# Decoder layer on eight cores: inverse roots as exp(-ln/2), scores from fp16 parts, two weight chunks rounded by GpSimd, new orders of work

## What was changed

Inverse roots become a logarithm and an exponential with scale -0.5 on ScalarE, in a table set that also serves the softmax; the reciprocals on VectorE fall away. Context keys, sequence keys and queries are kept as a high and a low fp16 part, keys scaled by 16, and a scores unit is three fp16 products in place of one fp32 product. Down weights (chunks 4 and 5) are rounded whole, in SBUF: magnitudes on ScalarE, floor on VectorE, both subtractions on GpSimd. The four lists and the order of the loads are new; fillers keep their number.

```diff
+BY_DVE = 4
+KSCALE = 16.0
+INVERSE_ROOTS = "natural_log_exp_and_others"
...
+            def inverse_root(v, src, scale, bias, logged, done):
+                act.activation(v, src, ACT.Ln, scale=scale, bias=bias).then_inc(S[logged], 1)
+                logs[logged] = logs.get(logged, 0) + 1
+                act.wait_ge(S[logged], logs[logged])
+                act.activation(v, v, ACT.Exp, scale=-0.5).then_inc(S[done], 1)
...
                 elif what == "ln_root":
-                    act.activation(var, var, ACT.Sqrt, bias=ln_eps).then_inc(S["ln_root"], 1)
+                    inverse_root(var, var, 1.0, ln_eps, "ln_log", "ln_root")
...
             def ln_invert(i):
                 dve.wait_ge(S["ln_root"], i + 1)
-                step(dve.reciprocal(mean_var[:, i % 2, 1:2], mean_var[:, i % 2, 1:2]), "ln_inv")
...
+                if what == "k_low":
+                    dve.wait_ge(S["k_ctx_out"], i + 1)
+                    dve.scalar_tensor_tensor(out=k_ctx_t[:, 1, i], in0=ps[:, k_bank[i]], scalar=wk_scale, in1=k_ctx_t[:, 0, i],
+                                             op0=ALU.mult, op1=ALU.subtract).then_inc(S["k_low"], 1)
+                elif what == "q_low":
+                    dve.wait_ge(S["q_t_out"], i + 1)
+                    cols = slice(i * W, (i + 1) * W)
+                    dve.tensor_tensor(q_pair[:, 1, cols], ps[:, 4 + i], q_pair[:, 0, cols], ALU.subtract).then_inc(S["q_low"], 1)
...
+                elif what == "k_seq_low":
+                    pool.wait_ge(S["k_seq_high"], i + 1)
+                    g = slice(2 * i, 2 * i + 2)
+                    pool.tensor_tensor(k_seq_pair[:, 1, g], k_seq_t[:, g], k_seq_pair[:, 0, g], ALU.subtract).then_inc(S["k_seq_low"], 1)
...
+                elif what == "pool_add":
+                    pool.wait_ge(S["mx_floored"], i - BY_DVE + 1)
+                    pool.tensor_tensor(ffn[:, i], mx_mag[:, i - BY_DVE], ffn[:, i], ALU.subtract)\
+                        .then_inc(S["pool_added"], 1)
+                elif what == "pool_round":
+                    pool.wait_ge(S["pool_added"], i - BY_DVE + 1)
+                    pool.wait_ge(S["mx_back_done"], i - 1)
+                    pool.tensor_tensor(mx_q[:, i % 2], mx_mag[:, i - BY_DVE], ffn[:, i], ALU.subtract).then_inc(S["pool_rounded"], 1)
...
+                elif what == "mx_floor":
+                    dve.wait_ge(S["pool_abs_done"], i - BY_DVE + 1)
+                    dve.tensor_scalar(mx_mag[:, i - BY_DVE], mx_mag[:, i - BY_DVE], 1.5 * ROUND, None, ALU.max).then_inc(S["mx_floored"], 1)
...
-                    last = pe.matmul(scores, keys, q_t[:, g * GW:(g + 1) * GW], start=True, stop=(kt != CT))
+                    for x, y in ((0, 0), (0, 1), (1, 0)):
+                        last = pe.matmul(scores, keys[:, x], q_pair[:, y, g * GW:(g + 1) * GW], start=(x == y), stop=(x == 1 and kt != CT))
...
 ACT_ORDER, the end:
-    ("xq", 1), ("silu", 0), ("down_turn", 0), ("down_turn", 1), ("iq", 0), ("iq", 1), ("iq", 2), ("iq", 3), ("ln_root", 3), ("root_table", 1),
+    ("xq", 1), ("silu", 0), ("root_table", 0), ("down_turn", 0), ("down_turn", 1), ("iq", 0), ("iq", 1), ("iq", 2), ("iq", 3), ("ln_root", 3),
 DVE_ORDER, the end:
-    ("halves", 0), ("mx_add", 10), ("mx_round", 10), ("mid_norm", 0), ("centre", 0), ("quant_x", 0), ("mx_add", 11), ("mx_round", 11), ("mx_clip", 5),
-    ("gate", 0), ("fin", 0),
+    ("drain", 4), ("mx_clip", 4), ("mx_turn", 3), ("mid_norm", 0), ("centre", 0), ("quant_x", 0), ("mx_clip", 5), ("gate", 0), ("fin", 0),
```

More of the change, by code:

```diff
@@ L57 @@
[L57 to L64, removed]
@@ L65 @@
-    ("warm", 1), ("xq", 0), ("gate", 0), ("warm", 3), ("down_turn", 1), ("residual", 0), ("iq", 0), ("iq", 1), ("iq", 2), ("down", 0), ("iq", 3),
-    ("down", 1), ("down", 2), ("down", 3),
+    ("residual_in", 0), ("cumsum", 0), ("residual_in", 1), ("k_ctx", 0), ("k_ctx", 1), ("spec_turn", 0), ("k_ctx", 2), ("attn_out", 0),
+    ("spec_turn", 1), ("k_ctx", 3), ("attn_out", 1), ("x1_turn", 0), ("v_ctx", 0), ("q_project", 0), ("x1_turn", 1), ("v_ctx", 1), ("q_project", 1),
+    ("k_seq", 0), ("q_turn", 0), ("v_ctx", 2), ("k_sums", 0), ("v_ctx", 3), ("k_select", 0), ("k_seq", 1), ("v_seq", 0), ("v_seq", 1), ("scores", 0),
@@ new lines @@
+    ("k_sums", 1), ("scores", 1), ("scores", 2), ("k_select", 1), ("q_turn", 1), ("scores", 3), ("scores", 4), ("products", 0), ("products", 1),
+    ("scores", 5), ("products", 2), ("scores", 6), ("scores", 7), ("products", 3), ("scores", 8), ("products", 4), ("scores", 9), ("products", 5),
+    ("scores", 10), ("products", 6), ("scores", 11), ("products", 7), ("scores", 12), ("products", 8), ("scores", 13), ("scores", 14),
+    ("products", 9), ("products", 10), ("o_turn", 0), ("scores", 15), ("products", 11), ("scores", 16), ("products", 12), ("scores", 17),
@@ new lines @@
+    ("products", 13), ("scores", 18), ("scores", 19), ("scores", 20), ("products", 14), ("products", 15), ("products", 16), ("products", 17),
+    ("o_turn", 1), ("scores", 21), ("products", 18), ("heads", 0), ("o_turn", 2), ("products_b", 18), ("products", 19), ("scores", 22),
+    ("products", 20), ("scores", 23), ("products_b", 19), ("heads", 1), ("products", 21), ("products", 22), ("products_b", 20), ("products", 23),
+    ("heads", 2), ("products_b", 21), ("o_turn", 3), ("products_b", 22), ("products_b", 23), ("heads", 3), ("o_turn", 4), ("fold", 0), ("heads", 4),
@@ L67 @@
+    ("warm", 1), ("xq", 0), ("down_turn", 0), ("gate", 0), ("warm", 3), ("down_turn", 1), ("residual", 0), ("iq", 0), ("iq", 1), ("iq", 2),
+    ("down", 0), ("iq", 3), ("down", 1), ("down", 2), ("down", 3),
 ]
 ACT_ORDER = [
-    ("features", 0), ("square", 0), ("square", 1), ("high", 0), ("root", 0), ("features", 1), ("root", 1), ("high", 1), ("m_out", 0), ("high", 2),
-    ("square", 2), ("high", 3), ("root", 2), ("square", 3), ("high", 4), ("root", 3), ("k_ctx", 0), ("k_ctx", 1), ("spec_turn", 0), ("k_ctx", 2),
@@ L71 @@
[L71 to L74, removed]
@@ L75 @@
-    ("exp", 8), ("exp", 9), ("mx_abs", 5), ("exp", 10), ("exp", 11), ("exp", 12), ("exp", 13), ("exp", 14), ("exp", 15), ("mx_abs", 6), ("o_turn", 0),
-    ("exp", 16), ("mx_abs", 7), ("exp", 17), ("mx_abs", 8), ("exp", 18), ("exp", 19), ("exp", 20), ("exp", 21), ("o_turn", 1), ("exp", 22),
-    ("mx_abs", 9), ("exp", 23), ("o_turn", 2), ("o_turn", 3), ("mx_abs", 10), ("o_turn", 4), ("ln_root", 2), ("mx_abs", 11), ("silu_table", 0),
-    ("xq", 1), ("silu", 0), ("down_turn", 0), ("down_turn", 1), ("iq", 0), ("iq", 1), ("iq", 2), ("iq", 3), ("ln_root", 3), ("root_table", 1),
+    ("features", 0), ("square", 0), ("square", 1), ("k_scale", 0), ("high", 0), ("root", 0), ("features", 1), ("root", 1), ("high", 1), ("m_out", 0),
@@ new lines @@
+    ("square", 2), ("square", 3), ("high", 2), ("root", 2), ("high", 3), ("root", 3), ("high", 4), ("k_ctx", 0), ("spec_turn", 0), ("k_ctx", 1),
+    ("k_ctx", 2), ("spec_turn", 1), ("ln_root", 0), ("x1_turn", 0), ("ln_root", 1), ("q_sq", 0), ("x1_turn", 1), ("k_ctx", 3), ("v_ctx", 0),
+    ("q_root", 0), ("mx_abs", 0), ("v_ctx", 1), ("k_seq", 0), ("v_ctx", 2), ("q_turn", 0), ("k_sums", 0), ("q_sq", 1), ("mx_abs", 1), ("v_ctx", 3),
+    ("k_root", 0), ("k_seq", 1), ("mx_abs", 2), ("q_root", 1), ("k_seq_high", 0), ("v_seq", 0), ("v_seq", 1), ("k_sums", 1), ("exp", 0), ("exp", 1),
@@ new lines @@
+    ("exp", 2), ("exp", 3), ("k_root", 1), ("mx_abs", 3), ("exp", 4), ("exp", 5), ("exp", 6), ("exp", 7), ("q_turn", 1), ("k_seq_high", 1),
+    ("exp", 8), ("exp", 9), ("exp", 10), ("exp", 11), ("mx_abs", 4), ("pool_abs", 4), ("exp", 12), ("exp", 13), ("exp", 14), ("mx_abs", 5),
+    ("exp", 15), ("exp", 16), ("exp", 17), ("exp", 18), ("o_turn", 0), ("mx_abs", 6), ("exp", 19), ("o_turn", 1), ("exp", 20), ("exp", 21),
+    ("mx_abs", 7), ("o_turn", 2), ("pool_abs", 5), ("exp", 22), ("exp", 23), ("o_turn", 3), ("o_turn", 4), ("ln_root", 2), ("silu_table", 0),
@@ L79 @@
+    ("xq", 1), ("silu", 0), ("root_table", 0), ("down_turn", 0), ("down_turn", 1), ("iq", 0), ("iq", 1), ("iq", 2), ("iq", 3), ("ln_root", 3),
 ]
 DVE_ORDER = [
-    ("tables", 0), ("norm_sum", 0), ("norm_sum", 1), ("unit", 0), ("unit", 1), ("low", 2), ("norm_sum", 2), ("low", 3), ("unit", 2), ("norm_sum", 3),
-    ("product", 0), ("low", 4), ("mx_scale", 0), ("unit", 3), ("product", 1), ("stats", 0), ("mx_add", 0), ("mx_round", 0), ("scale", 0),
-    ("stats", 1), ("scale", 1), ("mx_add", 1), ("k_inv", 0), ("mx_round", 1), ("mx_scale", 1), ("mx_clip", 0), ("q_rope", 0), ("q_scale", 0),
@@ L84 @@
[L84 to L87, removed]
@@ L88 @@
-    ("halves", 0), ("mx_add", 10), ("mx_round", 10), ("mid_norm", 0), ("centre", 0), ("quant_x", 0), ("mx_add", 11), ("mx_round", 11), ("mx_clip", 5),
-    ("gate", 0), ("fin", 0),
+    ("tables", 0), ("norm_sum", 0), ("norm_sum", 1), ("unit", 0), ("key_bias", 0), ("unit", 1), ("norm_sum", 2), ("norm_sum", 3), ("low", 2),
```

(111 more changed lines are left out.)

19 lines of the change are left out of this document (4 added, 15 removed).

## The program it belongs to

```python
# 1: mixing by FFT, 16 heads of 16
qf, kvf = l2_normalize(fft(x @ W_q.T)), l2_normalize(fft(x @ W_kv.T))
x = layernorm(x + real(ifft(qf * cumsum(kvf, axis=1))) @ W_o.T)
# 2: attention over 512 context rows and the causal 256, 16 heads of 128, 4 key/value heads
q, k = rope(rms_norm(x @ wq, q_norm_w)), rope(rms_norm(x @ wk, k_norm_w))
k_ctx = rms_norm(ctx @ wk_ctx, k_norm_w)
probs = softmax(q @ concat(k_ctx, k).T / sqrt(128) + mask)
x = layernorm(x + (probs @ concat(ctx @ wv_ctx, x @ wv)) @ wo)
# 3: gated MLP of width 1024; activations and weights rounded in blocks of 32 to a shared power of two
gate, up = mx_linear(x, w_gate), mx_linear(x, w_up)
x = layernorm(x + mx_linear(silu(gate) * up, w_down))
```

## Where the time went without the edit

| | before |
|---|---|
| time, median of 3 runs | 89.95 us (89.42 to 92.03) |
| time of the profiled execution | 89.65 us |
| its span (slowest core; others from 86.1) | 87.7 us |
| TensorE busy | 80.3 us, 92% |
| VectorE busy | 65.2 us, 74% |
| ScalarE busy | 54.3 us, 62% |
| GpSimd busy | 31.0 us, 35% |
| chain that ended last | TensorE 70%, DMA 10%, VectorE 8%, ScalarE 4% |
| granted TensorE clock | 0.995 of full speed on this core |

### Profiler output for the unedited kernel

The page is one execution under the profiler, slowest core; times in us unless marked ns, Lnnn a source line. Parts: engine busy times, 40 slices in busy tenths (PEclk is TensorE's granted clock), DMA queues, the critical chain, the costliest instruction groups (busy, mean ns, idle before and its releaser), DMA issues.

```text
span 87.7 us, 1733 instructions; the slowest of 8 cores (86.1 to 87.7 us)
## 1 busy us (share of the span) xinstructions
PE 80.3 (92%) x587; PEld 58.1 (66%) x587; DVE 65.2 (74%) x158; ACT 54.3 (62%) x126; POOL 31.0 (35%) x28
## 2 busy tenths in 40 slices
PE   5998896999999999999999999999999999889920
PEld 5995745844553735824588989989699557658510
DVE  0000636899996789999996999999697778999641
ACT  0602419886579644859888978574767273761880
POOL 2000008200170000099995696695470160026000
PEclk9999999999999999999999999999999999999997
DMA  0899899999999999997100000000000000000001
GB/s 0 179 285 209 279 347 269 273 377 398 297 269 328 352 346 358 359 301 258 54 0 0 0 0 0 7 0 0 0 0 0 0 0 7 0 0 0 7 0 30
DMA packets 4183, 12.26 MB, mean 140 GB/s; under 512 B 720, under 2 KB 1360, under 8 KB 3920
## 3 DMA queue, kind: packets, MB, share of 16 engines
q1 hardware_dynamic: 3744, 11.83, 42.3%
q10 hardware_dynamic: 432, 0.33, 1.9%
HBM read 12.09 MB, written 0.07 MB: 139 GB/s over the span
## 4 chain that ended last, share of the span: by engine, by line
PE 70%; DMA 10%; DVE 8%; ACT 4%; SPq 3%; issue 2%; ACTq 0%
PE ps L886 12%; PE ps L866 12%; PE ps L715 12%; DMA ctx_t<-in_ctx_t 10%; PE ps L808 4%; PE ps L816 4%; PE ps L825 4%; PE ps L917 3%; SPq L271 3%; PE ps L787 2%; PE ps L920 2%; PE ps L767 2%; PE ps L838 2%; PE ps L894 2%; ACT L376 1%
## 5 line engine op out<-in xcount | busy, mean ns | idle before, releaser
L333 POOL TENSOR_TENSOR mx_s<-mx_q,mx_blocks 128x1024 bf16<-128x1024 bf16 x6 | 11.5, 1912 | 15.2 <-DVE mx_q L662 15.2
L326 POOL TENSOR_TENSOR ffn<-ffn,mx_blocks 128x1024 f32<-128x1024 f32 x6 | 11.4, 1914 | 9.6 <-DVE mx_blocks L645 9.5
L437 ACT ACTIVATE probs<-ps,small 128x256 f32<-128x256 f32 x24 | 12.5, 564 | 3.6 <-PE ps L866 3.3
L886 PE MATMUL ps<-values,probs 128*128 128x129 f32 x96 | 13.2, 275 | 0.0
L886 PEld LDWEIGHTS ps<-values,probs 128*128 128x128 f32 x96 | 12.7, 191 | 0.8
L724 PE MATMUL ps<-warm 128*128 128x128 bf16 x146 | 10.5, 242 | 1.1 <-DVE warm L474 1.1
L724 PEld LDWEIGHTS ps<-warm 128*128 128x128 bf16 x146 | 10.0, 111 | 1.5 <-DVE warm L474 1.1
L650 DVE SCALAR_TENSOR_TENSOR ffn<-ps,ffn 128x512 f32<-128x512 f32 x12 | 8.2, 687 | 1.6 <-ACT ps L466 1.5
L866 PE MATMUL ps<-wk_ctx,k_ctx_t 128*128 128x256 f32 x32 | 8.7, 380 | 0.0
L466 ACT ACTIVATE ps<-ffn 128x512 f32<-128x512 bf16 x12 | 7.2, 603 | 1.9 <-DVE mx_q L658 1.1
L658 DVE SCALAR_TENSOR_TENSOR mx_q<-ps,ffn 128x512 bf16<-128x512 f32 x12 | 8.2, 682 | 0.2
...
## 6 DMA issues: line engine op xcount, KB each, us to landing
...
ctx_t<-in_ctx_t SPq DMA_DIRECT2D x2, 256.0 KB, 9.1
wk_ctx<-in_wk_ctx SPq DMA_DIRECT2D x2, 256.0 KB, 9.0
...
```

What stands on the lines that cost most here:

```text
L326: pool.tensor_tensor(by_block(ffn[:, i]), by_block(ffn[:, i]), per_block(mx_blocks[:, 1, i]), ALU.mult)\
L333: pool.tensor_tensor(by_block(mx_s[:, i % 2]), by_block(mx_q[:, i % 2]), per_block(mx_blocks[:, 2, i]), ALU.mult)\
L437: act.activation(probs[:, i], ps[:, SBANKS[i % 3], 0:GW], ACT.Exp, bias=other_bias if kt == KT - 1 else shift, scale=k_rms[:, kt * NKV + g ...
L886: last = pe.matmul(ps[:, o_bank(g, r), r * VW:(r + 1) * VW], probs[:, i, r * P:(r + 1) * P], values[:, kt, g], start=(i % KT == 0 and r == ...
```

## A guess before measuring

TensorE's summed work was taken to bound the kernel from 14 to 73 us. 89.6 - 2.6 (scores) - 0.3 (two norms) + 0.2 (TensorE gaps) = 86.9 us, range 85.2 to 89.2 us.

## Measured

Slower: a run takes 2.9% more time than it did.

The changed kernel takes 92.14 us (median of 4 runs, 91.84 to 93.45), the kernel before 89.74 us (median of 4, 89.42 to 92.03). The ratio is 1.0289, 95% interval 1.0242 to 1.0335: slower by 2.9%, where 86.9 us and a gain were forecast. The profiled execution took 92.18 us, with a span of 90.4 us on its slowest core. The experiments further down ran on two other chips, where the kernel before took 93.91 and 96.92 us (medians); there nearly every execution of every kernel, the kernel before too, was in a slower state, with a granted TensorE clock between 14 and 60 us of 0.87 to 0.91 on cores 0 to 3 and mostly 0.94 to 0.98 on cores 4 to 7, so total times are compared within one chip only.

A forecast was written before the change was run, and what follows sets the result against it.

The forecast's parts named there:

- TensorE sets the end up to 73 us: From 14 to 73 us the chain of waits lies on TensorE alone, so its summed work sets the end there.
- a scores unit falls from 0.43 to 0.325 us: Scores on TensorE: three fp16 products replace one fp32 product, saving 0.107 us in each of 24 units, 2.6 us.
- 0.2 us had been allowed for gaps: On TensorE: 0.2 us added to the forecast time for gaps.
- The added work, some 10 us on GpSimd: GpSimd: four passes of about 1.9 us for two chunks, two of about 1.2 us for key parts, beside the path.
- GpSimd has 11.3 us free between 44 and 73 us: Room on GpSimd for its some 10 us of new work, with more free before 44 us.
- The strongest way to the other side: GpSimd rounds chunk 5 late; VectorE waits before the gate, TensorE for low parts at scores' start; some 4 us, giving 91 us.
- The two norms behind the scores: Second and last norm: -0.3 us; dropped reciprocals pay for two instructions replacing the root; the earlier table load helps little.

## Afterwards

### Why the prediction was wrong

The main cause of the slowdown: the two GpSimd passes over weight chunk 5 run exactly while VectorE quantises x, behind the second norm, where the whole kernel waits for VectorE. Two instructions on 128 x 4 numbers, 0.23 and 0.17 us before, took 0.82 and 1.98 us. That is 2.4 us of standstill; the norm ahead of them is 0.2 us shorter, which leaves 2.2 us more from the second norm's statistics to the turn of quantised x on TensorE (5.55 us, before 3.35 us). TensorE was idle for 3.03 us of it, and 0.64 us after it had resumed work its granted clock fell from 1.00 to 0.50 for 3.4 us, which cost another 1.57 us. The two parts together were isolated on other chips: with two such passes added to the kernel before and nothing else, it took 97.80 us in place of 93.91 us; with chunk 5 alone given back to VectorE the changed kernel fell from 97.29 to 94.74 us, and the stretch from the second norm to the last from 14.3 to 10.6 us. The part of the clock was isolated too: with more fillers in the wait the clock stayed at 1.00, and the stretch behind took 7.22 us in place of 8.79 us. The slowdown of 2.9% against the kernel before was itself not repeated there: beside the 97.29 us of the changed kernel the kernel before took 96.92 us, at a TensorE clock reduced for both.

Point by point:

- *TensorE sets the end up to 73 us, and a scores unit falls from 0.43 to 0.325 us, 2.6 us in all.* Right: 0.33 us in the chain, and scores hold 8.0 us of it (8.9% of 90.4) where they held 10.4 us (11.9% of 87.7), 2.4 us less. From the cumulative sum to the second norm the slowest core took 55.85 us, before 57.84 us: 2.0 us less. That is 0.4 us short of what the scores gained, where 0.2 us had been allowed for gaps.
- *The added work, some 10 us on GpSimd, lies beside the path if the new orders are good; GpSimd has 11.3 us free between 44 and 73 us.* This is the step that failed. The sum of GpSimd's work was about right (11.1 us more, 42.1 us after 31.0 us) and it was on time: its last rounding ended at 76.81 us, and VectorE came to clip it at 77.92 us. But free time on an engine was taken as free of cost. What counts is what VectorE does while GpSimd runs, and the row that would have shown it was in the trace of the kernel before: an instruction there on 128 x 16 numbers took 0.55 us, against 0.17 us of its neighbours, and ended at 80.35 us, 0.04 us after a GpSimd pass (78.40 + 1.91):

```profile
78.40 1.91 POOL L333 TENSOR_TENSOR mx_s<-mx_q,mx_blocks 128x1024 bf16<-128x1024 bf16 x1 [6.76 <-DVE mx_q L662]
...
79.80 0.55 DVE L508 TENSOR_SCALAR small<-small 128x16 uint32<-128x16 uint32 x1
80.38 0.18 DVE L509 TENSOR_SCALAR small<-small 128x16 int32<-128x16 int32 x1
```

- *The strongest way to the other side: chunk 5 rounded late, VectorE waiting to clip it, TensorE waiting for low parts, some 4 us.* The place was right, the mechanism wrong, and that the size is near (2.2 us and the clock's 1.57 us come to 3.8 us) is chance. VectorE didn't wait for GpSimd's result, but stood still inside its own instructions; and TensorE had no such waits at the start of the scores.
- *The two norms behind the scores gain 0.3 us.* About right, 0.2 and 0.07 us. In the second norm the reciprocal fell away, and the first instruction of the quantisation starts 1.39 us after the statistics in place of 1.59 us; with chunk 5 back on VectorE the way to the turn of x is 3.14 us, 0.21 us less than the 3.35 us before. The last norm gained 0.07 us from its statistics to the end. The table load was gone, but the logarithm and the exponential with the wait between them take 0.53 us from the start of one to the end of the other, where one root took 0.29 us.
- *Left out: TensorE's clock.* A wait was priced at its own length. In the profile before the clock was full through this stretch, and after 44 fillers TensorE waited 0.38 us; in the changed kernel the same fillers left it idle for 3.03 us. 1.57 us is what the clock cost, shown by 92 fillers in place of 44 (clock 1.00 and 7.22 us in place of 8.79 us) and by the two of eight cores of the changed kernel whose clock did not fall (7.21 us).
- *Left out: the order of the loads.* On the slowest core the combination of the output matrix waited 1.46 us for the table of the inverse transform, now loaded behind the first half of the context, and the cumulative sum began 1.26 us later. Over all profiles such waits came on 17 of 40 cores with the new order and on 1 of 24 with the old. But with the old order put back the slowest core started latest of all, at 18.34 us. So this part was seen in the profile and not settled; with chunk 5 back on VectorE, and the new orders, loads and fp16 parts kept, the kernel took less than the kernel before on the same chip (92.92 against 93.91 us, and 94.74 against 96.92 us), so together they don't make the slowdown.

The Trainium skill has a rule that fits the standstill, on its page "SBUF — State Buffer", section "SBUF: two separate sides": GpSimd shares a pair of SBUF ports with some kinds of VectorE instruction, and whichever comes first holds it for its whole instruction. The traces agree in that VectorE's two instructions ended 0.03 us after GpSimd's passes. They agree too in that not every VectorE instruction is held: while the first pass ran, statistics and centring from PSUM took 0.43 and 0.35 us, as before, and a maximum over 128 x 128 numbers in SBUF 0.29 us.
